# Attention's first maxima, the fills of ones and the output weight: what waits for what at the start of attention

### Which function is being tuned?

```python
ga = (2 * (ga >= 0) - 1) * jnp.maximum(jnp.abs(ga), 0.25)    # gb likewise
h = _layernorm(x) * (1 + ca) + sa
# attention: q, k, v by low-rank projections, rotary halves
scores = jnp.einsum('bhqd,bhkd->bhqk', q, k) * scale
scores = jnp.where(causal[None, None], scores, -jnp.inf)
att = jax.nn.softmax(scores, axis=-1)
y = jnp.einsum('bhqk,bhkd->bhqd', att, v).transpose(0, 2, 1, 3).reshape(b, t, c)
x = x + ga * (y @ Wc)
h = _layernorm(x) * (1 + cb) + sb
x = x + gb * experts(h)      # top 2 of 8 experts of width 512 and 4 that pass h through
```

### What was edited?

The fills of ones become POOL's first work in the attention block. PE's wait for them moves from ahead of all its work to the first scores. The loads of the output weight and of the clamped rows are issued behind those of the values and behind the first group's maxima rows; POOL multiplies them in its body of the second group; and the two loads that overwrite the clamped rows follow at the end of SP's body of that group.

```diff
@@ SP: body, and the start of the block
                     if again:
                         load(n + R, r)
                         load_v(n + R, r)
+                    if n == 1:
+                        sp.wait_ge(wc_done, B)
+                        sp.dma_start(k["sbc"][:, :, :, :], wide(d["sbc_rows"][None, :, :, :], 0, P)).then_inc(row_ld, 16)
+                        sp.dma_start(k["gb"][:, :, :], wide(d["gb_rows"][None, :, :], 0, P)).then_inc(row_ld, 16)
 
                 for n in range(1, R):
                     load(n, n)
+                for n in range(R):
+                    load_v(n, n)
+                maxima(0, 0)
                 for c in range(KC):
                     rows = a["L0_attn_Wc"][c * P:(c + 1) * P, :].rearrange("(h d) n -> d h n", d=DH)
                     sp.dma_start(k["wc"][:, 0, c, :], rows).then_inc(wc_ld, 16)
                 sp.dma_start(k["sbc"][:, :, 0, :], wide(d["ga_rows"][None, :, :], 0, P)).then_inc(wc_ld, 16)
-                for n in range(R):
-                    load_v(n, n)
-                sp.wait_ge(wc_done, B)
-                sp.dma_start(k["sbc"][:, :, :, :], wide(d["sbc_rows"][None, :, :, :], 0, P)).then_inc(row_ld, 16)
-                sp.dma_start(k["gb"][:, :, :], wide(d["gb_rows"][None, :, :], 0, P)).then_inc(row_ld, 16)
-                maxima(0, 0)
@@ POOL
+                def weights():
+
+                    pool.wait_ge(wc_ld, 16 * (KC + 1))
+                    apart(pool)
+                    for b in range(B - 1, -1, -1):
+                        ga = k["sbc"][:, b, 0, None, :]
+                        pool.tensor_tensor(k["wc"][:, b, :, :], k["wc"][:, 0, :, :], wide(ga, 1, KC), ALU.mult).then_inc(wc_done, 1)
+
                 def body(n, r, more=True):
                     for m in DIAG:
+                        if m == DIAG[-KPJ] and n == 1:
+                            weights()
                         if m == DIAG[-KPJ] and more:
                             split(n + 1)
                         mask(n, (NKT * r + m) % NPB, m)
 
-                pool.wait_ge(wc_ld, 16 * (KC + 1))
-                apart(pool)
-                for b in range(B - 1, -1, -1):
-                    ga = k["sbc"][:, b, 0, None, :]
-                    pool.tensor_tensor(k["wc"][:, b, :, :], k["wc"][:, 0, :, :], wide(ga, 1, KC), ALU.mult).then_inc(wc_done, 1)
-                pool.wait_ge(wc_done, B)
                 for r in range(R):
                     pool.memset(ks[r][SROWS:SROWS + MROWS, :, :], 1.0).then_inc(pool_init, 1)
                     pool.wait_ge(pool_init, r + 1)
@@ PE
                     if s == 0:
+                        if n == 0:
+                            pe.wait_ge(pool_init, R)
                         pe.wait_ge(m_ld, M_LD * n + M_LD + 1)
-                pe.wait_ge(pool_init, R)
```

### Where does the old version spend its time?

One profiled execution on the slowest core, in us unless ns is written; L12 is line 12 of the kernel. 1 busy time (PEld: TensorE's weight loads), 2 busy tenths in 40 slices (PEclk: granted clock), 3 DMA queues, 4 the chain that ended last, 5 costly groups with the idle time before them and its releaser, 6 DMA issues. The chain is left out here.

```text
span 2987.6 us, 45814 instructions
## 1 busy us (share of the span) xinstructions
PE 2562.4 (86%) x16092; PEld 1306.9 (44%) x16093; DVE 1964.4 (66%) x2798; ACT 1499.0 (50%) x2726; POOL 728.9 (24%) x776
## 2 busy tenths in 40 slices
PE   7982089999999999999999999997765798898880
PEld 4551023333333333333333333331554677787770
DVE  5883098888788888878887888750564333565564
ACT  2663005777777777777777777787222211111110
POOL 2443300101110111011011101110357122573454
PEclk8996558999999999999999999999776899999995
DMA  5897701236514541553255224000864422453443
GB/s 158 233 255 190 134 0 63 38 89 121 116 30 99 118 77 61 111 119 47 80 121 118 36 42 73 13 12 19 237 183 140 145 89 90 132 161 114 131 133 121
DMA packets 243916, 317.43 MB, mean 106 GB/s; under 512 B 31360, under 2 KB 198176, under 8 KB 241312
## 3 DMA queue, kind: packets, MB, share of 16 engines
q1 hardware_dynamic: 202144, 246.72, 34.9%
q0 software_dynamic: 16896, 46.16, 4.9%
q10 hardware_dynamic: 24704, 22.32, 2.2%
HBM read 161.08 MB, written 153.24 MB: 105 GB/s over the span
## 5 line engine op out<-in xcount | busy, mean ns | idle before, releaser
L1065 DVE TENSOR_REDUCE mxc<-ps 128x2 f32<-128x1024 f32 (+4 forms) x1168 | 1298.1, 1148 | 380.1 <-PE ps L979 195.6
L1046 ACT ACTIVATE probs<-ps 128x512 f32<-128x512 f32 (+1 forms) x2240 | 1184.3, 587 | 401.1 <-PE ps L1002 371.1
L974 PE MATMUL ps<-ks,qs 96*128 96x512 bf16 (+3 forms) x2560 | 696.4, 362 | 134.4 <-POOL ks L955 121.3
L1002 PE MATMUL ps<-qs,ks 99*128 99x512 bf16 (+3 forms) x2560 | 736.3, 350 | 6.5 <-ACT probs L1046 4.5
L1018 PE MATMUL ps<-probs,vs 128*32 128x512 f32 (+3 forms) x5120 | 600.0, 541 | 1.2 <-issue 0.5
L1002 PEld LDWEIGHTS ps<-qs,ks 99*128 99x128 bf16 x2560 | 216.0, 97 | 607.0 <-ACT probs L1046 461.1
L939 POOL TENSOR_SCALAR_AFFINE_SELECT probs<-probs 128x512 f32<-128x512 f32 x256 | 162.9, 637 | 991.7 <-ACT probs L1046 991.7
L974 PEld LDWEIGHTS ps<-ks,qs 96*128 96x128 bf16 x2560 | 240.6, 99 | 347.9 <-POOL ks L955 121.7
L1614 ACT ACTIVATE hid_t<-ps 128x512 f32<-128x512 f32 x125 | 74.6, 597 | 497.7 <-PE ps L1587 430.5
L1587 PE MATMUL ps<-x_t,w_at 128*128 128x128 f32 x2000 | 264.2, 287 | 48.5 <-DVE w_at L1635 42.1
L1587 PEld LDWEIGHTS ps<-x_t,w_at 128*128 128x128 f32 x2000 | 243.7, 199 | 91.2 <-issue 64.2
(11 more groups left out here) (169 smaller groups left out, 1774.2 us busy)
## 6 DMA issues: line engine op xcount, KB each, us to landing
ks<-k_parts SPq DMA_DIRECT2D x96, 256.0 KB, 12.5
qs<-q_parts SPq DMA_DIRECT2D x96, 256.0 KB, 13.9
v_ones<-vout SPq DMA_DIRECT2D x64, 256.0 KB, 3.5
vs<-v_ones SPq DMA_DIRECT2D x16, 1024.0 KB, 26.0
attn_t<-o_sb SPq DMA_DIRECT2D x64, 256.0 KB, 3.3
xs<-slot_x SPq DMA_DIRECT2D x128, 128.0 KB
slot_y<-ys ACTq DMA_DIRECT2D x122, 128.0 KB, 1.7
slot_x<-zero SPq DMA_DIRECT2D x24, 640.0 KB, 7.2
```

The source lines that it names most:

```text
L974: ins = pe.matmul(o[:, h, :], qs[r][0:SROWS, h0 + h, i * P:(i + 1) * P], ks[r][0:SROWS, h0 + h, 512 * c:512 * c + w], start=first, stop=no ...
L1002: ins = pe.matmul(o[:, h, :], ks[r][0:SROWS + MROWS, h0 + h, j * P:(j + 1) * P], qs[r][0:SROWS + MROWS, h0 + h, J * QJ + lo:(J + 1) * QJ], ...
L1046: act.activation(probs[:, (NKT * r + m) % NPB, h0:h0 + nh, 0:QJ - lo], st_view(r, s), ACT.Exp, scale=DH ** -0.5).then_inc(exp_done, 1)
L1065: dve.tensor_reduce(mxc[:, h0:h0 + nh, i, c], red_view(u, at), AX_X, ALU.max).then_inc(red_done, 1)
```

### How fast was the old version?

| what | value |
|---|---|
| median of 3 runs | 2986.36 us (2984.59 to 2988.47) |
| the profiled execution, its own time | 2989.37 us |
| its span in the trace | 2987.6 us |
| PE busy | 2562.4 us, 86% of the span |
| DVE busy | 1964.4 us, 66% |
| ACT busy | 1499.0 us, 50% |
| POOL busy | 728.9 us, 24% |
| mean granted TensorE clock | 0.915 of full speed |

### Faster or slower?

The kernel now needs 2.9% less time.

After the change the kernel takes 2900.61 us (median of 8 runs, 2891.90 to 2905.82) against 2987.0 us before in runs beside it (median of 8, 2983.41 to 2989.81): 86.4 us less, a ratio of 0.971 with a 95% interval of 0.9698 to 0.9723. The profiled execution took 2902.03 us, its span is 2900.3 us.

What follows compares the result with a forecast made beforehand. The prediction took one chain of waits, no engine's work, to bound the start of attention. Standstill of 86.0 us less about 3 gave 83 us: 2986.4 - 83 = 2903 us, range 2896 to 2918.

Steps and rivals of the forecast that it cites:

- The start of attention is bound by one chain of waits: Start of attention: TensorE's first matmul waits on GpSimd's chain, not on any engine's work; 86.0 us of standstill go.
- The stretch from first product to first scores keeps its length: First group's maxima, first matmul to first scores: 98.3 us at half clock should stay the same.
- 0 to 10 us of contention with the loads: First group's maxima: next groups' loads now run beside them instead of ahead; 0 to 10 us allowed.
- a mask behind them: Group 1: GpSimd's weight products, 4.92 us, move there; a mask behind them can hold TensorE 2 to 3 us once.
- Everything after shifts as a whole: After the first scores, which come near 381 us: all later work moves earlier as a whole.
- The way to end slower: Scores: TensorE runs a whole group at half clock, losing another 105 us, ending near 3008 us; chance of slower 0.02.

### Why was the prediction right?

The prediction said 2903 us, in a range of 2896 to 2918; the measured time is 2900.61 us. Its points in turn:

- **The start of attention is bound by one chain of waits, and 86.0 us of standstill go: right, and this is the main cause.** TensorE stood ready while GpSimd waited for the clamped gate rows, multiplied the output weight and filled rows of ones, which the first products do not read. Most of that chain was GpSimd's wait for a load: it ended at 343.01 us. The keys and queries of the next two groups were issued from 283.21 us on and the gate rows behind them, at 302.23 us, and the DMA share was 1.02 from 283 to 343 us: the DMA engines were full by the profile. TensorE's first product moved from 368.92 to 282.33 us, 86.6 us, and the kernel's time fell by 86.4 us. With TensorE's wait moved to the first scores and everything else left as before, the kernel took 2900.71 us, the whole gain. With the new order of loads, fills and products but the wait left ahead of TensorE's work, it took 2925.76 us.
- **The stretch from first product to first scores keeps its length: right.** 98.39 us after, 98.33 us before. It was at half clock (0.50 granted) both times, though TensorE had stood for 33.60 us ahead of it and no longer for 121.30, and DVE was busy 88.91 of 98 us after.
- **0 to 10 us of contention with the loads that now run beside the maxima: the cost was nil.** The DMA share in that stretch rose from 0.00 (over 369 to 467 us before) to 0.65 (282 to 380 us after), and the stretch grew by 0.06 us. The fills, too, took 20.87 us beside DVE's reductions and 20.88 us alone. The Trainium skill ("SBUF — State Buffer", section "Who interferes with whom") says that a DMA never contends with a compute engine, and that on this chip VectorE's reduction never contends with GpSimd for the SBUF ports that the two share; both agree with these numbers.
- **The weight products, 4.92 us, move into GpSimd's work on the second group, and a mask behind them (GpSimd's zeroing of what lies above the diagonal) holds TensorE by 2 to 3 us: mis-sized; the cost was nil.** What stands behind the products is not a mask but the next split, and GpSimd was idle there already before the change:

```profile
630.80 0.64 POOL L939 TENSOR_SCALAR_AFFINE_SELECT probs<-probs 128x512 f32<-128x512 f32 x1 [1.18 <-ACT probs L1046]
661.13 0.24 POOL L923 CAST mparts<-negm 128x64 bf16<-128x64 f32 x1 [29.69 <-DVE negm L1070]
```

  After the change the products fall into that gap:

```profile
545.50 0.63 POOL L940 TENSOR_SCALAR_AFFINE_SELECT probs<-probs 128x512 f32<-128x512 f32 x1 [1.19 <-ACT probs L1052]
546.10 4.95 POOL L949 TENSOR_TENSOR wc<-wc,sbc 128x512 f32<-128x512 f32 x4
575.83 0.24 POOL L924 CAST mparts<-negm 128x64 bf16<-128x64 f32 x1 [24.77 <-DVE negm L1076]
```

  Behind the products POOL is idle for 24.77 us more, until DVE's maxima are there. TensorE does not notice, by the stretches of the same execution (length; busy us of PE, PEld, DVE, ACT and POOL; granted clock, DMA share, GB/s):

```profile
546.00:551.00 5.00, 5.00 (x40) 2.27 (x39) 4.42 (x6) 4.33 (x9) 5.00 (x5) 1.00 0.01 3
551.00:566.00 15.00, 15.00 (x89) 4.72 (x86) 12.04 (x11) 11.91 (x24) 0.05 (x1) 1.00 0.05 18
```

  And by the waits of PE over the whole of attention after its first scores and into the first output product (engine, tile, line, what ended the wait: us, times, longest):

```profile
PE ps L1276 <- DVE num L1311: 16.5, 1, 16.5
PE ps L1009 <- ACT probs L1052: 4.5, 16, 0.4
...
PE ps L1025 <- POOL probs L940: 0.4, 1, 0.4
```

  The only wait of PE for a mask in 16 groups is 0.4 us, and it is at the end of attention, at 1994.02 us; the kernel before has the same one of 0.4 us.
- **Everything after shifts as a whole: right within 1.3 us.** First scores came 86.5 us earlier, the last values 85.2 us. The difference is the clock's, as the last section works out.
- **The way to end slower, a whole group of scores at half clock for another 105 us: did not happen.** TensorE had its full clock again about 9 us after the first scores, against about 6 us before.

The sum was 83 us because 3 us were put down for a mask; the gain is 86.4 us. In the traces the first product gained 0.6 us more than the 86.0 forecast. Most of that is the block's own opening, 0.5 us sooner in the execution after the change (VectorE's first memset starts at 282.41 us, before at 282.94), behind code that the edit leaves alone.

### What carries over to other kernels?

Look at what an engine's first wait guards, not only at when it ends. Here one semaphore stood for rows that the first 98 us of products never read, and moving that wait to its first real reader was worth 86 us, while reordering the work behind it, which was most of the edit, added margin and no time. Where such a wait can't be moved, shorten its chain instead: with the new order of fills, loads and products, but the wait kept ahead of TensorE's work, 62 of the 86 us came back already (2925.76 against 2987.98 us in the runs beside it).

### What did the runs show of the hardware?

The moment at which TensorE's full clock comes back after its scores begin differs a little between executions. Stretches of 2 us after the change, which begin 6, 8 and 10 us behind the first scores (columns as in the stretches above; the third from the end is the granted clock):

```profile
386.72:388.72 2.00, 2.00 (x13) 1.56 (x12) 0.99 (x2) 0.86 (x3) 0.63 (x1) 0.50 0.00 0
388.72:390.72 2.00, 2.00 (x12) 0.38 (x10) 1.57 (x2) 1.09 (x2) 0.63 (x1) 0.76 0.00 0
390.72:392.72 2.00, 2.00 (x20) 0.71 (x17) 1.47 (x2) 0.60 (x1) 0.64 (x1) 1.00 0.00 0
```

The same stretches of the kernel before:

```profile
473.25:475.25 2.00, 2.00 (x19) 1.35 (x21) 1.44 (x2) 1.51 (x5) 0.64 (x1) 0.89 0.00 0
475.25:477.25 2.00, 2.00 (x22) 0.51 (x16) 1.72 (x3) 1.05 (x2) 0.64 (x1) 1.00 0.00 0
```

A mean of 0.76 is 0.48 of the stretch at half clock (1.2 GHz) and 0.52 at full (2.4 GHz), so full clock begins near 389.7 us, 9.0 us behind the first scores; before, 0.89 puts it near 473.7 us, 6.4 us behind them. The 2.5 us more at half clock (8.96 against 6.44) are an estimated 1.3 us of work at full clock, and as much is lost between the first scores and the last values. The other three runs bear this out. By the same reckoning full clock began 8.6 us behind the first scores with the wait alone moved, 8.1 with the fills first as well, and 8.2 with the new order but the wait kept; half of what each is above 6.4 us gives a loss of 1.1, 0.8 and 0.9 us. The stretch from the first scores to the last scores' weights was 1610.14 us before, 1611.45 after, and 1611.25, 1610.94 and 1611.09 us in these three: longer than before by 1.3, 1.1, 0.8 and 0.95 us. These are single executions, so whether the change itself moves the moment of full clock is left open. The Trainium skill ("TensorE: Matmul & The Clock Gate", section "What's actually happening") calls the number of matmuls that a kernel runs before full clock variable from run to run. No run here tests that: the five moments, 6.4 to 9.0 us, come from five different kernels with one trace each.

Through the whole stretch of the first maxima the granted clock stayed at 0.50: before, after (PE busy 84.52 of 98 us by the profile), and when TensorE was held back to 302.45 us by the wait kept ahead of its work. It rose only behind the first scores. Why it did not rise sooner is not shown by these runs.
